# Two ScalarE-fetched tiles a round instead of one in a graph layer, and zeros written from a repeated source

### What is the reference?

```python
h = maximum(layernorm(x), 0)                 # N=12500, D=64, H=4 heads, DH=16
for l in range(2):
    Q, K, V = h @ wq, h @ wk, h @ wv         # (N, H, DH)
    Eh = edge_attr @ we                      # (E, H, DH), E=200000
    s = sum(K[src] * Q[dst] * Eh, -1) / sqrt(DH)
    score = exp(clip(s, -5, 5))
    wV = segment_sum(V[src] * score, dst)
    Z = segment_sum(score, dst)
    h1 = layer_norm(h + (wV / (Z + 1e-6)) @ wo + bo) * g1 + be1
    h = layer_norm(h1 + relu(h1 @ w1 + b1) @ w2 + b2) * g2 + be2
return x + h
```

### What does the change do?

ScalarE fetches the last tile of groups 12 and 24 (the first of the next round), 128 rows over the twelve groups before it, 10 or 11 in each, into a buffer of its own for each of the two. The starts of a group's rows are read ahead of the exponentials with the first half of its rows; the other half follows the attribute load. GpSimd gathers seven tiles instead of eight in these groups. The zeros that clear the sums come from a buffer of a tenth instead of a quarter of a partition's share, repeated ten times in one transfer instead of four. Buffers of the fallback branch are laid into others. Left out of the diff here: declarations, the fallback branch, the host's lists, and the messages, which take their values from the same buffers as the keys.

```diff
@@ -73,6 +73,8 @@
 SW = D + H
 CREDIT = 4
 NEWTON = 3
+ZERO_FILLS = 1
+ZERO_REPEATS = 10
 RSQRT_MAGIC = float(0x5F3759DF)
 GATHER_PASSES = 6
 assert (ITERS - 1) % GATHER_PASSES == 0
@@ -88,13 +90,15 @@
 SP_STRIDE = 32
 ROW_BYTES = 2 * D * 4
 assert SP_PART[1] < SP_STRIDE and ITERS == ROUND * ROUNDS + 1 and SP_ROUND * TILE_EVERY == ROUND * RING
-ACT_USED_AT = 20
-ACT_PART = [P * c // ACT_USED_AT for c in range(ACT_USED_AT + 1)]
-ACT_STRIDE = 8
+ACT_EVERY = 12
+ACT_ROUND = ROUND * RING // ACT_EVERY
+ACT_PART = [P * c // ACT_EVERY for c in range(ACT_EVERY + 1)]
+ACT_STRIDE = 16
+assert ACT_ROUND * ACT_EVERY == ROUND * RING and -(-P // ACT_EVERY) <= ACT_STRIDE and ACT_EVERY % RING == 0
 assert GATHER_PASSES == ROUND
 LIST_WORDS = SP_TILES * TILE_EVERY * SP_STRIDE // P
-ACT_WORDS = ROUNDS * ACT_USED_AT * ACT_STRIDE // P
-assert LIST_WORDS * P == SP_TILES * TILE_EVERY * SP_STRIDE and ACT_WORDS * P == ROUNDS * ACT_USED_AT * ACT_STRIDE
+ACT_WORDS = ROUNDS * ACT_ROUND * ACT_EVERY * ACT_STRIDE // P
+assert LIST_WORDS * P == SP_TILES * TILE_EVERY * SP_STRIDE and ACT_WORDS * P == ROUNDS * ACT_ROUND * ACT_EVERY * ACT_STRIDE
 FIRSTS = 8
 
 
@@ -403,10 +404,9 @@
 
             def zero_sums(l):
 
-                part = S_ROWS // ZERO_FILLS
-                for k in range(ZERO_FILLS):
-                    sp.dma_start(sums[l][k * part:(k + 1) * part, :].rearrange("(p r) c -> p (r c)", p=P),
-                                 zeros[:]).then_inc(sums_zeroed[l], 16)
+                rows = sums[l].rearrange("(p k r) c -> p k (r c)", p=P, k=ZERO_REPEATS)
+                sp.dma_start(rows, zeros[:].unsqueeze(1).to_broadcast([P, ZERO_REPEATS, S_ROWS // P * SW // ZERO_REPEATS]))\
+                    .then_inc(sums_zeroed[l], 16)
 
             def row_starts(k, c):
                 _, starts = nc.values_load_multi_w_load_instructions(
@@ -541,13 +541,13 @@
                                 in_offset=bass.IndirectOffsetOnAxis(ap=src_slot[:, s, t:t + 1], axis=0),
                             ).then_inc(kv_gathered[s], 16)
 
+                    gather_group(l * GROUPS, 0)
                     with pool.Fori(0, (ITERS - 1) // GATHER_PASSES) as trip:
-                        for k in range(GATHER_PASSES * RING):
+                        for k in range(1, GATHER_PASSES * RING + 1):
                             gather_group(l * GROUPS + GATHER_PASSES * RING * trip + k, k % RING,
-                                         TILES - int(k % TILE_EVERY == TILE_EVERY - 1 or k == ACT_USED_AT))
-                    for s in range(RING - 1):
+                                         TILES - int(k % TILE_EVERY == TILE_EVERY - 1 or k % ACT_EVERY == 0))
+                    for s in range(1, RING - 1):
                         gather_group((l + 1) * GROUPS - RING + s, s)
-
                     gather_group((l + 1) * GROUPS - 1, RING - 1, LAST_TILES)
             with pool.Else():
                 for l in range(L):
@@ -911,21 +911,26 @@
                 act.wait_ge(attn_ready, done(l * ITEMS + j - 1))
                 act.dma_start(nsum[:, 0:w], window_rows(sums[l], j * PAIR, w)).then_inc(nsum_loaded, 16)
 
-            def fetch_rows(l, t, p):
-
-                if p >= ACT_USED_AT:
-                    return
-                if p == 0:
-                    act.wait_ge(msg_ready, done(l * GROUPS + ROUND * RING * t + ACT_USED_AT - ROUND * RING))
+            def row_starts(l, t, p):
+
+                tile, part = divmod(p, ACT_EVERY)
+                k = ACT_ROUND * t + tile
+                if part == 0 and (l > 0 or tile == ACT_ROUND - 1 or not isinstance(t, int)):
+                    act.wait_ge(msg_ready, done(l * GROUPS + ACT_EVERY * (k + 1 - ACT_ROUND)))
                     act.sem_inc(act_passed, 1)
-                table = kv_table[l].rearrange("n c -> (n c)").bitcast(U8).unsqueeze(0)
                 _, starts = nc.values_load_multi_w_load_instructions(
-                    act_all[0:1, bass.ds((t * ACT_USED_AT + p) * ACT_STRIDE, ACT_PART[p + 1] - ACT_PART[p])],
+                    act_all[0:1, bass.ds((k * ACT_EVERY + part) * ACT_STRIDE, ACT_PART[part + 1] - ACT_PART[part])],
                     engines=[mybir.EngineType.Activation], min_val=0, max_val=(NP_ - 1) * ROW_BYTES,
                     skip_runtime_bounds_check_because="an edge's source is a node, so below N")
-                for r, start in zip(range(ACT_PART[p], ACT_PART[p + 1]), starts):
-                    act.dma_start(act_kv[r:r + 1, :].bitcast(U8), table[:, bass.ds(start, ROW_BYTES)])\
-                        .then_inc(act_kv_fetched, 16)
+                return list(zip(range(ACT_PART[part], ACT_PART[part + 1]), starts))
+
+            def fetch_rows(l, p, rows):
+
+                tile = p // ACT_EVERY
+                table = kv_table[l].rearrange("n c -> (n c)").bitcast(U8).unsqueeze(0)
+                for r, start in rows:
+                    act.dma_start(act_kv[r:r + 1, tile, :].bitcast(U8), table[:, bass.ds(start, ROW_BYTES)])\
+                        .then_inc(act_kv_fetched[tile], 16)
 
             def wait_tables(l):
                 if l == 0:
@@ -1036,7 +1041,8 @@
                                 if first and s == 0:
                                     load_nsum(l, i - LAG, l * GROUPS + 4 * i - 2)
                                 if not last:
-                                    fetch_rows(l, t, RING * j + s)
+                                    rows = row_starts(l, t, RING * j + s)
+                                    fetch_rows(l, RING * j + s, rows[:len(rows) // 2])
                                 if ending:
                                     if l + 1 < L:
                                         copy_h2_t(b, wb)
@@ -1056,6 +1062,8 @@
                                 load_attr(4 * i + s + RING, s, n + RING)
                             if second and s == 0:
                                 relu_hidden(l, b, wb)
+                            if edges and not last:
+                                fetch_rows(l, RING * j + s, rows[len(rows) // 2:])
                             if second and s == 3 and (edges or not first) and not ending:
                                 store_item(l, i - LAG - 1, b, wb)
                             if not edges and not first and s == 0:
@@ -1340,27 +1348,33 @@
             def of_sp(j, s):
                 return (RING * j + s) % TILE_EVERY == TILE_EVERY - 1
 
-            def of_act(j, s):
-                return RING * j + s == ACT_USED_AT
+            def act_tile(t, j, s):
+
+                g = RING * j + s
+                if g % ACT_EVERY or (g == 0 and isinstance(t, int) and t == 0):
+                    return None
+                return (g // ACT_EVERY - 1) % ACT_ROUND
 
             def use_keys(l, t, j, s, n, last_pass):
 
-                by_sp, by_act = of_sp(j, s), of_act(j, s)
+                by_sp, a = of_sp(j, s), act_tile(t, j, s)
                 tile = (RING * j + s) // TILE_EVERY
-                a_round = sum(TILES - int(of_sp(k, s) or of_act(k, s)) for k in range(ROUND))
+                fetched = [int((RING * k + s) % ACT_EVERY == 0 or of_sp(k, s)) for k in range(ROUND)]
+                a_round = TILES * ROUND - sum(fetched)
                 short = (TILES - LAST_TILES) * int(s == RING - 1)
-                a_layer = ROUNDS * a_round + TILES - short
-                so_far = sum(TILES - int(of_sp(k, s) or of_act(k, s)) for k in range(j + 1)) - short * int(last_pass)
-                mine = LAST_TILES if last_pass and s == RING - 1 else TILES - int(by_sp or by_act)
+                whole_first = int(s == 0)
+                a_layer = ROUNDS * a_round + whole_first + TILES - fetched[0] - short
+                so_far = whole_first + TILES * (j + 1) - sum(fetched[:j + 1]) - short * int(last_pass)
+                mine = LAST_TILES if last_pass and s == RING - 1 else TILES - int(by_sp or a is not None)
                 dve.wait_ge(kv_gathered[s], 16 * (l * a_layer + so_far) + 16 * a_round * t)
                 dve.wait_ge(edge_projected, done(n))
                 last = v.tensor_tensor(prod[:, 0:mine], kv[:, s, 0:mine, 0:D], e_bank[:, 0:mine], ALU.mult)
                 if by_sp:
                     dve.wait_ge(sp_kv_fetched[l][tile % 2], 16 * P * (tile // 2 + 1) + 16 * P * (SP_ROUND // 2) * t)
                     last = v.tensor_tensor(prod[:, mine], sp_kv[:, tile % 2, 0:D], e_bank[:, mine], ALU.mult)
-                if by_act:
-                    dve.wait_ge(act_kv_fetched, 16 * P * (l * ROUNDS + t + 1))
-                    last = v.tensor_tensor(prod[:, mine], act_kv[:, 0:D], e_bank[:, mine], ALU.mult)
+                if a is not None:
+                    dve.wait_ge(act_kv_fetched[a], 16 * P * (l * ROUNDS + t + int(j + s > 0)))
+                    last = v.tensor_tensor(prod[:, mine], act_kv[:, a, 0:D], e_bank[:, mine], ALU.mult)
                 last.then_inc(key_used, 1)
 
             def use_queries(n, tiles):
```

(52 more changed lines are left out.)

### Where does the old version spend its time?

One profiled execution on the slowest core, in us unless ns is written; L12 is line 12 of the kernel. 1 busy time (PEld: TensorE's weight loads), 2 busy tenths in 40 slices (PEclk: granted clock), 3 DMA queues, 4 the chain that ended last, 5 costly groups with the idle time before them and its releaser, 6 DMA issues.

```text
span 3966.8 us, 95692 instructions
## 1 busy us (share of the span) xinstructions
PE 3014.7 (76%) x21512; PEld 2860.7 (72%) x21512; DVE 2394.7 (60%) x7919; ACT 1044.3 (26%) x2426; POOL 2884.5 (73%) x3060
## 2 busy tenths in 40 slices
PE   6777787777887777777867778777777777787776
PEld 5776777777777767677757777777777777776775
DVE  5566666566656666666635565666666665656666
ACT  4222222222222222222212222222222222222222
POOL 2777777777777777777647777777777777777774
PEclk8777767777677777767656676666766766767666
DMA  7334333333333333333323333333333333333332
GB/s 220 94 91 128 93 92 93 94 91 93 93 91 96 91 93 92 96 91 94 86 59 88 89 88 90 92 89 90 88 90 91 90 88 90 88 90 91 90 89 61
DMA packets 341927, 371.54 MB, mean 94 GB/s; under 512 B 198274, under 2 KB 240388, under 8 KB 341348
## 3 DMA queue, kind: packets, MB, share of 16 engines
q0 software_dynamic: 97472, 199.82, 18.6%
q10 hardware_dynamic: 196544, 141.18, 13.5%
q1 hardware_dynamic: 47460, 26.67, 2.3%
HBM read 329.28 MB, written 38.07 MB: 93 GB/s over the span
## 4 chain that ended last, share of the span: by engine, by line
POOL 70%; issue 23%; PE 2%; DVE 2%; SPq 1%; DMA 1%; POOLq 1%; ACT 0%; ACTq 0%; DVEq 0%
POOL kv L539 70%; SPq L422 1%; POOLq L537 0%; DMA kv<-kv_table,src_slot 0%; SPq L412 0%; PE acc_bank L674 0%; POOLq L535 0%; PE e_bank L693 0%; PE hid_bank L615 0%; PE q_bank L663 0%; PE q_bank L693 0%; PE nt_bank L686 0%; PE e_bank L654 0%; DVE c_ssq L1157 0%; DMA nsum<-sums 0%
## 5 line engine op out<-in xcount | busy, mean ns | idle before, releaser
L539 POOL DMA_INDIRECT kv<-kv_table,src_slot x3046 | 2880.3, 946 | 1026.9 <-issue 1022.7
L654 PE MATMUL e_bank<-we_sb,attr 128*128 128x128 f32 x3132 | 712.7, 400 | 768.5 <-DVE prod L1357 645.2
L654 PEld LDWEIGHTS e_bank<-we_sb,attr 128*128 128x128 f32 x3132 | 622.3, 295 | 811.1 <-issue 810.3
L663 PE MATMUL q_bank<-q_win,onehot_t 80*128 80x64 f32 x6252 | 964.7, 320 | 15.8 <-issue 15.8
L663 PEld LDWEIGHTS q_bank<-q_win,onehot_t 80*128 80x128 f32 x6252 | 922.8, 234 | 72.2 <-issue 72.2
L1357 DVE TENSOR_TENSOR prod<-kv,e_bank 128x512 f32<-128x512 f32 (+1 forms) x392 | 263.2, 671 | 909.6 <-DMA kv<-kv_table,src_slot 865.5
L674 PE MATMUL acc_bank<-msg,onehot_f 128*80 128x68 f32 x6252 | 752.1, 298 | 0.0
L674 PEld LDWEIGHTS acc_bank<-msg,onehot_f 128*80 128x80 f32 x6252 | 725.3, 214 | 0.0
L872 ACT CAST onehot_t<-t_bank 80x1024 f32<-80x1024 bf16 x393 | 394.6, 1004 | 760.7 <-PE t_bank L647 570.6
L879 ACT ACTIVATE iota_bank<-clip 128x32 f32<-128x32 f32 x392 | 78.8, 201 | 1616.6 <-DVE clip L1379 1212.4
L1387 DVE TENSOR_TENSOR msg<-kv,iota_bank 128x512 f32<-128x512 f32 (+1 forms) x392 | 262.2, 669 | 226.8 <-ACT iota_bank L879 222.5
(11 more groups left out here) (137 smaller groups left out, 2277.8 us busy)
## 6 DMA issues: line engine op xcount, KB each, us to landing
sp_kv<-kv_table SPq DMA_DIRECT2D x8192, 0.5 KB
attr<-in_edge_attr_t ACTq DMA_DIRECT2D x396, 256.0 KB
kv<-kv_table,src_slot POOLq DMA_INDIRECT x3046
act_kv<-kv_table ACTq DMA_DIRECT2D x2048, 0.5 KB
sums<-carry ACTq DMA_DIRECT2D x392, 21.2 KB
q_win<-q_table ACTq DMA_DIRECT2D x392, 20.0 KB
sums<-zeros SPq DMA_DIRECT2D x8, 850.0 KB, 8.3
nsum<-sums ACTq DMA_DIRECT2D x94, 68.0 KB
```

The costliest lines, as they stand in the source:

```text
L539: nc.gpsimd.indirect_dma_start(out=kv[:, s, t, :], out_offset=None, in_=kv_table[l][:, :], in_offset=bass.IndirectOffsetOnAxis(ap=src_slot ...
L654: last = pe.matmul(e_bank[:, t::TILES // 2, :], attr[:, s, t * P:(t + 1) * P], we_sb[:, l, :], start=True, stop=True)
L663: last = pe.matmul(q_bank[:, t, :], onehot_t[:, s % 2, t, :], q_win[:, s % 2, :], start=True, stop=True)
```

### What were the times without the change?

| | before |
|---|---|
| time, median of three | 3974.54 us |
| profiled execution, its time | 3968.65 us |
| its span | 3966.8 us |
| GpSimd busy | 2884.5 us (73%), 3060 instructions |
| TensorE busy | 3014.7 us (76%) |
| VectorE busy | 2394.7 us (60%) |
| ScalarE busy | 1044.3 us (26%) |
| transfers issued for act_kv | 2048 of 0.5 KB, by ScalarE |
| transfers issued for sp_kv | 8192 of 0.5 KB, by SyncE |
| transfers issued for the zeros | 8 of 850.0 KB, by SyncE |

### What was expected?

GpSimd's gathers were taken to bound the kernel: 16 fewer at 1.28 us save 20 us of 3.97 ms, with ScalarE's added 8 us a pass just fitting into slack; forecast 3955 us, range 3944 to 3984.

### What happened to the run time?

The kernel needs nearly the same time, 0.49% less.

The kernel after took 3954.22 us (median of five runs, 3954.13 to 3956.96) against 3974.54 us, median of the runs of before beside it (3965.46 to 3975.84). The ratio is 0.9951, 95% interval 0.994 to 0.9962: faster by 0.5%, or 20.3 us.

The account below looks back on a forecast made before the run.

Parts of the forecast that it names:

- The sum of the gathers: GpSimd's gathers: 8 fewer a layer, 16 in all, each about 1.28 us and all on the path, 20 us saved.
- The zeros: Clearing of the sums: written by one transfer instead of four, away from the path.
- SyncE and VectorE have room: VectorE takes 16 more split tiles while waiting 865.5 us for gathers; SyncE has room, waiting 186.4 us for VectorE.
- ScalarE's addition: ScalarE's row issue and start loads: 10 or 11 rows a group, 2 us more a group, about 8 us a pass.
- The slack that this was set against: Some 9 us of ScalarE's slack and 8.8 us of VectorE's gather waits a pass; the addition should just fit.
- The split of the rows: Five rows instead of six ahead of the exponentials, the rest after the attribute load, where ScalarE often waits for TensorE.

### Why was the prediction right, and where its sum was not?

The forecast was 3955 us, with a range of 3944 to 3984 us, and the measured time 3954.22 us. The main cause of the gain is that GpSimd, which bounds the kernel, runs 16 gathers less. It starts one every 1.25 us, in both kernels without a pause but for one between the layers; sixteen of them are 20.0 us, and the kernel became 20.3 us faster (15 to 24 us by the interval of the ratio). That the forecast came within 1 us of the time is partly luck, as that interval is wide and one comparison behind the verdict was wrong on both of its sides, as told below. Shown from the other side: with the new kernel left as it is and 32 gathers that nobody reads added, the time was 3986.27 us, 19.7 us above the 3966.57 us of the kernel before beside it, which runs 16 gathers less than that. So, by the two timed ratios, 1.24 us a gather, give or take 0.25 us, over both sides of the old count.

**The sum of the gathers.** It said 16 gathers of 1.28 us each, 20 us. Right; the price was a little high, since 0.34 us of idle time a gather contained the wait before the first one and the one between the layers. From one start to the next the trace shows 1.25 us, of which 0.30 us are idle. The Trainium skill, page "DMA: Bandwidth & Descriptors", section "SWDGE vs HWDGE vs iDMA", says that descriptors of GpSimd's transfers are computed in software by a GpSimd core, while those of SyncE and ScalarE come from dedicated hardware. The traces fit that: a gather keeps GpSimd busy for 0.95 us of 1.25 us, though they do not show what it computes in that time.

**The zeros.** It said that they lie away from the path. Right: with the zeros written by one transfer a layer instead of four, and nothing else changed, the kernel took 3966.51 us against 3966.57 us.

**SyncE and VectorE have room.** Right: SyncE's wait for buffers went from 186.4 to 212.8 us, and VectorE's busy time from 2394.7 to 2399.4 us. Not foreseen was that VectorE now waits for ScalarE's own rows, 48.0 us in all, where it never had. It cost GpSimd's gathers at most 0.9 us.

**ScalarE's addition.** It said 2 us more a group, 8 us a pass of four groups. As work that was slightly low. Ten or eleven rows take 3.5 to 3.9 us instead of 2.1 us for six, and loading their starts 1.4 to 1.6 us instead of 1.15. The sum compared only groups that had rows before, and four groups of every 24 had none. Counted over 24 groups from the timelines (128 rows at 0.35 us and 20 loads of starts before, 256 rows at 0.34 us and 24 loads after) it comes to about 9 us a pass.

**The slack that this was set against.** This step failed in size. It took VectorE's 865.5 us of waiting for gathers, 8.8 us a pass, as the room in the loop, and found that 8 us "should just fit". The 9 us of ScalarE's own slack that it named beside this are a count for which no row was shown. With three of every eight gathers and half of SyncE's rows left out, so that the loop of ScalarE, TensorE and VectorE was the bound, the kernel before took 3532.78 us against 3967.18 us (one execution each): room for 434 us, 4.4 us a pass. Of the same waits half was no slack, since VectorE, once let through, would only have waited for something else: in that run it waited 429.9 us for the exponentials instead of 222.5. The other side of the comparison was too large as well: with the same things left out, the new kernel took 3789.68 us, so the added work lengthens the loop by 2.6 us a pass and no more. The rest is spent while ScalarE would have waited, for TensorE above all, as the timeline shows for the rows behind the attribute load; how it divides between the waits was not measured. Had the whole 8 us lain in a loop with 4.4 us of room, the kernel would have lost some 3.6 us a pass, 350 us. Two errors of the same sign, in room and in need, left the verdict standing, and that was luck: 2.6 fits into 4.4. As the bound of the gathers itself fell by 0.2 us a pass, 1.6 us a pass are left.

**The split of the rows.** The prediction named it as a help: five rows instead of six ahead of the exponentials, the rest behind the load of the edge attributes. It is more than that; the change stands on it. With all ten or eleven rows ahead of the exponentials the kernel took 4372.74 us, 10% more than before, with the same 3030 gathers. ScalarE's copy of h_t, the operand of a matmul of the node layers, comes after the exponentials; TensorE waited for it 423.8 us in all instead of 164.4 us, and only then spread the queries of the next group. In the stretch looked at, after a pause of 6.76 us, sixteen of its matmuls took 3.67 us at a granted clock of 0.50 of full speed; a group later, after 2.77 us, they took 1.96 us at 0.96. Two microseconds of issuing in that place cost over 1 us a group; in the place behind the attribute load most of it is covered, in part by ScalarE's wait for TensorE (3.9 us in the group shown).

### What carries over to other kernels?

Where one engine bounds by a fixed price an item, take items from it and count them: the gain was the count times the time from one start to the next, 20.3 us measured (15 to 24) against 16 x 1.25 = 20.0 us. What the helper pays is decided by where in its program the new work stands, ahead of what others wait for or in front of its own wait; the same rows gave 0.5% or took 10%. Do not take another engine's waiting for the bound as slack of the rest: leave out so much of the bounding work once that it bounds no more, and read how long the remaining loop is, here 434 us shorter where the waits said 865 us.

### What did the runs show of the hardware?

The exchange is very uneven. A tile of 128 rows costs GpSimd 1.25 us of its time; row by row it costs ScalarE 128 x 0.34 = 44 us of issuing (eleven rows in 3.75 us), besides loading 128 starts. It pays only because most of that time is hidden: the loop through ScalarE grew by 257 us and stayed under the gathers. The Trainium skill, page "Trainium Kernel Development and Optimization", section "Key Constraints", says that transfers issued by SyncE, ScalarE and GpSimd run on the same 16 DMA engines, and that several issuers save only issue time. The traces agree: the rate moved stayed at 94 GB/s, and the gain is 16 gathers less for GpSimd to issue.

Twice as many rows issued by ScalarE slowed neither SyncE's rows (its waits for a free buffer, 186.4 us before and 212.8 us after, did not shrink) nor GpSimd's gathers (946 ns before, 945 ns with 3062 gathers and 4096 rows of ScalarE).

TensorE's mean granted clock differed between runs with the same 21512 matmuls: 0.747 and 0.749 of full speed in the two runs with part of the fetches left out (busy 81% and 75% of the span), 0.711 in the kernel after (76%) and 0.688 in the slowest (73%). The busy share alone does not order them; what else decides was not tried.
